# Routing by lists, gathered expert rows and accumulating scatters in place of sorted rows and a final gather

## The chip, the core and the metric

The kernel runs on one core of one Trainium2 chip. The metric is device microseconds (us) of one execution. Three executions of the kernel before took 2338.42, 2341.18 and 2348.57 us, a median of 2341.18 us. The profile was taken in a fourth execution.

## The reference

The input x has 6250 tokens (rows) of 512 numbers, and a graph of 100,000 edges. One layer is computed:

```python
xn = layernorm(x)
x  = x + gnn(xn, edges) + linear_attention(xn)     # 16 heads
y  = layernorm(x)
logits = y @ Wg                                    # 8 experts
top_logits, top_idx = top_k(logits, 2)
w  = softmax(top_logits)                           # two weights per token
x  = x + sum over the two experts e of w_e * (silu(y @ W1[e]) @ W2[e])
```

W1[e] is 512 x 256 and W2[e] is 256 x 512. The change lies behind the first addition and, for the preparation of the expert weights, beside it.

## The kernel before

The tokens lie in 49 tiles of 128 rows. The five engines run programs of their own and meet through semaphores; there are barriers between the program's blocks. Everything is written out by hand: the order of an engine's instructions is the order of the code, and a wait on an engine holds all that stands behind it on that engine.

The blocks in order: edges and degrees (to about 190 us), the edge sums with the q, k and v products (to about 1217 us), `mix`, `route`, `experts`. The first two are not touched.

`mix` goes over the 49 tiles with stages of different tiles interleaved by `staggered`. GpSimd (POOL) multiplies q by the sum of k (`times_k`), adds a bias (`add_bias`) and adds the results into acc, the layer's new x (`add_up`). VectorE (DVE) makes low parts, the division and the sums. SyncE (SP) loads q and x and stores each finished tile into a DRAM tensor x2_rows.

`route` goes over 7 chunks of 7 tiles. DVE normalises the tiles, TensorE (PE) turns them and multiplies by the gate, DVE picks the two best experts in small steps and counts each token's place among the rows of its expert. POOL then scatters each tile twice by indirect DMA (L483) into sorted_rows, where every expert has a region of its own. After the last chunk DVE computes which pairs of tiles (256 rows) exist, waits for all scatters and replaces the places (L732).

`experts` goes over the pairs of tiles, expert by expert. The inputs put 1869, 1588, 1495, 1438, 1824, 1452, 1522 and 1312 tokens on the eight experts, which makes 53 pairs. For a pair PE turns its 256 rows (`turn`, L128), multiplies by W1 (`product`, L138, into ps_h) and by W2 (ps_y), each product in three parts of high and low halves. ScalarE (ACT) makes silu and high parts, DVE low parts (s_tlo, x_tlo). In PE's order the first product of pair g comes first, then the turning of pair g + 1's rows, then pair g's second product. SP loads the rows of pair g + 2 as soon as the rows of g + 1 are turned, and stores y into expert_rows. POOL splits the weights of a later expert into high and low parts (L832, L836) when an expert is done. When all pairs are stored, POOL gathers for each tile the two result rows of each token from expert_rows (L866), DVE multiplies and adds them to x (L978), and ACT stores the tile into the output.

## Time and profile before

| | us |
|---|---|
| median of three runs | 2341.18 |
| the profiled execution's own time | 2341.49 |
| its span, first to last instruction | 2339.8 |
| `mix` ends (last moments on DVE) | 1617.4 |
| `route` ends (DVE's L732) | 1776.9 |
| PE's last product of the experts ends | 2179.3 |

The profile's page gives busy shares over the whole span: PE 77%, DVE 57%, POOL 54%, ACT 26%. These are means over stages with different limits. In the slices of 58.5 us, PE is busy at eight to nine tenths for most of the span, falls to two tenths in two slices around 1700 us and to nothing in the last two, while POOL and the DMA engines are busy there. The granted clock of PE is at 9 tenths or more except in slices 22, 30 and 31 and the last three, where it goes down to 5 tenths. The rows further down are read like this: a timeline has one line for an instruction (or several merged, with xN), with its start, its duration, its engine, its line and what it writes and reads; in square brackets stands how long its engine was idle before it and what ended that.

### The profile page before, as it was taken

To read this page: it belongs to the slowest core of one execution; us is meant where nothing else is said; L and a number is where in the kernel's file an instruction comes from. 1 tells how busy PE (TensorE), PEld (TensorE's weight loads), DVE (VectorE), ACT (ScalarE), POOL (GpSimd) and SP (SyncE) were. 2 spreads that over 40 slices of the span, in tenths; PEclk is the share of its full clock that TensorE was granted. 3 is DMA by queue.
4 is the path that set the end of the run, shared out by engine and by line. 5 is a ranking of instruction groups with operands and counts; after the bars stand their busy time and mean duration, and the time that the engine had idled before them with its cause. 6 is when DMAs were issued, how large, how long until landed. Compare 5 with 4: busy or idle time off the path is not lost. (4 is left out here: it accounts for less than half of the span.)

```text
span 2339.8 us, 40611 instructions
## 1 busy us (share of the span) xinstructions
PE 1798.0 (77%) x9801; PEld 1313.5 (56%) x9802; DVE 1330.5 (57%) x2746; ACT 598.9 (26%) x1090; POOL 1254.9 (54%) x1220
## 2 busy tenths in 40 slices
PE   2770788889899999999997999997922999999200
PEld 1660455555555555555655777776612888878200
DVE  3788444444444555555556999996631444454454
ACT  0754111111111111111112222222611666656100
POOL 0211777777777777777773555554674111120475
PEclk9999999999999999999998999999965999999655
DMA  4305777777777777777773333332475666655687
GB/s 157 130 0 220 229 233 235 231 233 233 235 234 232 230 233 231 233 233 234 233 218 118 113 111 108 108 110 88 157 278 197 205 198 201 202 170 188 207 272 233
DMA packets 181016, 451.16 MB, mean 193 GB/s; under 512 B 24845, under 2 KB 25870, under 8 KB 180986
## 3 DMA queue, kind: packets, MB, share of 16 engines
q0 software_dynamic: 80128, 263.26, 37.4%
q1 hardware_dynamic: 80418, 149.13, 19.1%
q10 hardware_dynamic: 20440, 38.45, 4.4%
q8 instruction: 9, 0.15, 0.0%
q14 instruction: 21, 0.17, 0.0%
HBM read 339.11 MB, written 111.63 MB: 193 GB/s over the span
## 5 line engine op out<-in xcount | busy, mean ns | idle before, releaser
L1448 POOL DMA_INDIRECT gathered<-gather_table,src_col x784 | 755.3, 963 | 288.3 <-issue 228.0
L1480 PE MATMUL ps_sum<-gathered,one_hot 128*128 128x512 f16 x1952 | 456.9, 381 | 88.4 <-DMA gathered<-gather_table,src_col 50.9
L1562 DVE TENSOR_SCALAR one_hot<-iota,tile_start,dst_col 128x128 bf16 x976 | 247.7, 338 | 241.3 <-issue 241.3
L1480 PEld LDWEIGHTS ps_sum<-gathered,one_hot 128*128 x1952 | 175.5, 98 | 330.5 <-issue 147.1
L1550 DVE TENSOR_TENSOR acc<-acc,ps_sum x245 | 168.6, 688 | 249.6 <-PE ps_sum L1480 247.5
L138 PE MATMUL ps_qv<-w_qkv_thi,xn_tlo 128*128 128x512 f32 x392 | 171.8, 438 | 0.0
L243 POOL TENSOR_TENSOR acc<-proj_t,g 128x512 f32 (+1 forms) x49 | 63.5, 1296 | 169.8 <-DVE g L361 169.8
L138 PE MATMUL ps_qv<-w_qkv_thi,xn_thi 128*128 128x512 f32 x392 | 153.9, 393 | 0.0
L138 PE MATMUL ps_qv<-w_qkv_tlo,xn_thi 128*128 128x512 f32 x392 | 153.2, 391 | 0.0
L965 DVE TENSOR_TENSOR s_tlo<-s,s_thi 128x256 fp32r<-128x256 f32 x106 | 70.2, 668 | 131.8 <-ACT s_thi L929 131.8
L483 POOL DMA_INDIRECT sorted_rows<-acc,place x98 | 95.8, 978 | 49.5 <-issue 29.6
L866 POOL DMA_INDIRECT chosen<-expert_rows,place_now x98 | 101.9, 1040 | 37.2 <-issue 20.7
L978 DVE SCALAR_TENSOR_TENSOR x_e<-chosen,top_w,x_e 128x512 f32 (+1 forms) x98 | 74.0, 756 | 78.8 <-DMA chosen<-expert_rows,place_now 71.5
L128 PE MATMUL ps_x_e<-ident,rows 128*128 128x128 f32 x432 | 57.8, 278 | 77.3 <-DMA rows<-sorted_rows 77.3
L1524 ACT ACTIVATE q<-ps_qv 128x512 f32<-128x512 f32 x49 | 29.3, 598 | 285.0 <-PE ps_qv L138 285.0
L128 PEld LDWEIGHTS ps_x_e<-ident,rows 128*128 128x128 f32 x432 | 49.8, 144 | 77.6 <-DMA rows<-sorted_rows 77.6
L138 PEld LDWEIGHTS ps_qv<-w_qkv_thi,xn_tlo 128*128 128x128 f32 x392 | 74.2, 189 | 27.9 <-DVE xn_tlo L1577 5.8
L1531 ACT COPY v<-ps_qv 128x512 f32<-128x512 f32 x49 | 28.8, 587 | 237.7 <-PE ps_qv L138 237.7
L138 PE MATMUL ps_k<-w_qkv_thi,xn_tlo 128*128 128x512 f32 x196 | 86.1, 440 | 0.0
L1529 ACT ACTIVATE k<-ps_k 128x512 f32<-128x512 f32 x49 | 29.3, 597 | 220.8 <-PE ps_k L138 220.8
L138 PEld LDWEIGHTS ps_qv<-w_qkv_thi,xn_thi 128*128 128x128 f32 x392 | 73.8, 188 | 17.0
L138 PEld LDWEIGHTS ps_qv<-w_qkv_tlo,xn_thi 128*128 128x128 f32 x392 | 74.1, 189 | 14.9
(305 smaller groups left out, 4194.1 us busy)
## 6 DMA issues: line engine op xcount, KB each, us to landing
rows<-sorted_rows SPq DMA_DIRECT2D x55, 512.0 KB, 3.7
expert_rows<-y SPq DMA_DIRECT2D x53, 512.0 KB, 3.0
gathered<-gather_table,src_col POOLq DMA_INDIRECT x784, 3.8
q_rows<-q ACTq DMA_DIRECT2D x49, 256.0 KB, 3.9
proj_rows<-q_rows SPq DMA_DIRECT2D x49, 256.0 KB, 2.8
x_rows<-acc SPq DMA_DIRECT2D x49, 256.0 KB, 2.1
x_e<-x_rows SPq DMA_DIRECT2D x49, 256.0 KB, 3.2
x_rows_b<-in_x SPq DMA_DIRECT2D x48, 256.0 KB, 4.0
```

What stands on the lines that cost most here:

```text
L128: last = pe.transpose(out[:, c * P:(c + 1) * P], rows[:, c * P:(c + 1) * P], ident)
L138: last = pe.matmul(out, left[a][:, c, :], right[b][:, c, :], start=c == 0 and a == 1, stop=c == chunks - 1 and a + b == 0)
L243: pool.tensor_tensor(acc[:, t, :], x_rows[b][:, :], g[b % 2][:, :], ALU.add).then_inc(x2_set, 1)
L483: pool.indirect_dma_start(sorted_rows, bass.IndirectOffsetOnAxis(place[:, t, n:n + 1], 0), acc[:, t, :], None).then_inc(scattered, 16)
L866: pool.indirect_dma_start(chosen[n % 4][:, k, :], None, expert_rows, bass.IndirectOffsetOnAxis(place_now[n // 4][:, n % 4, k:k + 1], 0)).t ...
L965: dve.tensor_tensor(s_t[1][:, f, :], s[:, f, :], s_t[0][:, f, :].bitcast(F32), ALU.subtract).then_inc(s_lo_set, 1)
L978: dve.scalar_tensor_tensor(x2[:, t, :], chosen[b][:, k, :], top_w[:, k, bass.ds(t, 1)], x2[:, t, :], ALU.mult, ALU.add).then_inc(done, 1)
L1448: pool.indirect_dma_start(ring[:, g, e, :, :].rearrange("p a d -> p (a d)"), None, table, bass.IndirectOffsetOnAxis(src_col[:, at:at + 1], ...
L1480: last = pe.matmul(ps_sum[:, half, :], one_hot[:, half, e, :], ring[:, g, e, part, :], start=e == 0 and part == 0, stop=e == GE - 1 and pa ...
L1524: act.activation(q[:, :], ps_qv[:, :], ACT.Relu).then_inc(q_set, 1)
L1550: dve.tensor_tensor(acc[:, window, :], acc[:, window, :], ps_sum[:, before % 2, :], ALU.add).then_inc(pair_added, 1)
L1562: last = dve.tensor_scalar(one_hot[:, half, e, :], iota[:, :], start, dst_col[:, bass.ds(at * GE + e, 1)], ALU.add, ALU.is_equal)
```

## The change

- The expert weights are split in `mix`. SP loads a quarter of an expert's weights per tile, ACT copies the high part, POOL subtracts the low part, SP stores both into DRAM tensors w1_parts and w2_parts; 32 such units stand behind the ordinary work of the first 32 tiles. `mix` stores its tiles into the output itself instead of x2_rows.
- `route` scatters nothing. The normalised chunk with two more columns per row (the first weight and a term for the second) is stored in order into token_rows, 514 numbers per row. After the last chunk DVE builds two lists from one-hot matrices, in 6 batches of 19 columns that PE multiplies: take_from (which token's row stands at each place of the sorted order) and add_to (which output row its result belongs to). The one-hot matrices have 114 x 19 and 128 x 19 numbers of 2 bytes per partition.
- `experts` gathers the 128 rows of each half of a pair from token_rows by indirect DMA on POOL (`take`), weights the results when they leave PSUM, and adds each half to the output by an indirect DMA that accumulates (`add`). An `add` of pair g waits for both of pair g - 1. There are two result buffers y for the first 48 pairs, which are written out one by one on POOL with fixed index columns. The remaining 5 run in a loop, with the index columns copied by DVE into take_now and add_now and one result buffer. Split weights are loaded by SP. The last stage (L866, L978, the store by ACT) is gone.

The diff, cut to its core:

```diff
--- before.py
+++ after.py
-        w_gnn, b_gnn, w_proj, b_proj):
...
 
 
...
@@ -167,6 +185,8 @@
         q_t = [[sb(f"q_t{b}{n}", [P, C, P], F32R) for n in ("hi", "lo")] for b in (0, 1)]
...
+                def store_unit(e, b):
+                    sp.wait_ge(w_second, 4 * e + b + 1)
+                    to = (w1_parts, w2_parts)[b % 2]
+                    sp.dma_start(to[bass.ds(e, 1), :, :, b // 2, :].rearrange("e p a f -> p (e a) f"), w_two[b % 2][:, :, :].bitcast(F32)
+                                 ).then_inc(w_two_stored[b % 2], 16)
+
+                def store_and_load(e, b):
+                    store_unit(e, b)
+                    if b < 2:
+                        load_unit(e, b + 2)
+                    elif not isinstance(e, int) or e < NEXP - 1:
+                        load_unit(e + 1, b - 2)
+
+                sp.wait_ge(weight_lo_set, C + 1)
+                for b in (0, 1):
+                    load_unit(0, b)
+                staggered(sp, (4, load_q), (3, load_x), (0, store), first=store_and_load, turns_of_first=NEXP)
                 sp.wait_ge(x2_stored, 16 * NT)
...
+                def low_unit(e, b):
+                    pool.wait_ge(w_first, 4 * e + b + 1)
+                    pool.tensor_tensor(w_two[b % 2][:, 1, :], w_raw[b % 2], w_two[b % 2][:, 0, :].bitcast(F32),
+                                       ALU.subtract).then_inc(w_second, 1)
...
+                def high_unit(e, b):
+                    n = 2 * e + b // 2
+                    act.wait_ge(w_raw_loaded[b % 2], 16 * n + 16)
+                    act.wait_ge(w_two_stored[b % 2], 16 * n + 16)
+                    act.copy(w_two[b % 2][:, 0, :], w_raw[b % 2]).then_inc(w_first, 1)
...
-                    for n in (0, 1):
-                        pool.indirect_dma_start(sorted_rows, bass.IndirectOffsetOnAxis(place[:, t, n:n + 1], 0),
-                                                acc[:, t, :], None).then_inc(scattered, 16)
...
+                for k in range(BATCHES):
+                    pe.wait_ge(hot_built, 2 * k + 2)
+                    pe.wait_ge(hot_coded, k + 1)
+                    for s in range(BATCH_COLS):
+                        last = pe.matmul(ps_list[:, 0:2 * TILES], in_hot[k % 2][:, :, s],
+                                         coded[k % 2][:, :, :, s].rearrange("p a t -> p (a t)"),
+                                         start=k == 0 and s == 0, stop=k == BATCHES - 1 and s == BATCH_COLS - 1)
+                    last.then_inc(hot_used, 1)
...
+                for k in range(BATCHES):
+                    act.wait_ge(hot_built, 2 * k + 1)
+                    act.activation(coded[k % 2][:, 0, :, :].rearrange("p t s -> p (t s)"),
+                                   tile_hot[k % 2][:, :, :].rearrange("p t s -> p (t s)"), ACT.Copy,
+                                   scale=row_one[:, 0:1]).then_inc(hot_coded, 1)
...
+                def weigh(k):
+                    to = rows[k % 3]
...
+                    run([lambda: dve.tensor_copy(to[:, :, D], first_w[:, :])])
+                    dve.tensor_copy(to[:, :, D + 1], second_w[:, :]).then_inc(weighed, 1)
...
+                for k in range(BATCHES):
...
+                    if k >= 2:
+                        dve.wait_ge(hot_used, k - 1)
+                    dve.tensor_tensor(tile_hot[k % 2], number[:, 0:TILES, :], of(tile_h, TILES), ALU.is_equal
+                                      ).then_inc(hot_built, 1)
+                    dve.tensor_tensor(in_hot[k % 2], number, of(in_tile_h, P), ALU.is_equal)
+                    dve.wait_ge(hot_built, 2 * k + 1)
+                    dve.tensor_tensor(coded[k % 2][:, 1, :, :], tile_hot[k % 2], of(code_h, TILES), ALU.mult
+                                      ).then_inc(hot_built, 1)
...
+                step(dve.tensor_copy(code_f, ps_list[:, TILES:2 * TILES]))
...
+                step(dve.tensor_scalar(take_from[:, 0:TILES], found, 1.0, None, ALU.subtract))
...
-                def load_and_store(g):
-                    sp.wait_ge(x_turned, 2 * g + 4)
-                    settle(sp)
-                    load(g + 2)
-                    for n in (0, 1):
-                        sp.wait_ge(y_set[n], g + 2)
-                    sp.dma_start(expert_rows[bass.ds(g * 2 * P, 2 * P), :].rearrange("(t p) d -> p t d", p=P),
-                                 y[:, :, :]).then_inc(y_stored, 16)
...
+                for e in range(2, NEXP):
+                    sp.wait_ge(weights_used, e - 1)
+                    for to, of in ((w1_t, w1_parts), (w2_t, w2_parts)):
+                        sp.dma_start(to[e % 2][:, :, :, :].bitcast(F32).rearrange("p a c f -> p (a c f)"),
+                                     of[e].rearrange("p a u f -> p (a u f)")).then_inc(w_loaded[e % 2], 16)
...
+                def take(g, index):
+                    for n in (0, 1):
+                        if not isinstance(g, int) or g > 0:
+                            pool.wait_ge(x_turned, 2 * g + n - 1)
+                            pool.wait_ge(weighed, 2 * g + n - 1)
+                            settle(pool)
+                        pool.indirect_dma_start(rows[n][:, :], None, token_rows,
+                                                bass.IndirectOffsetOnAxis(index[:, n:n + 1], 0)
+                                                ).then_inc(rows_loaded[n], 16)
+
+                def add(g, index, half):
+                    for n in (0, 1):
+                        pool.wait_ge(y_set[n], g + 2)
+                        if n == 0 and (not isinstance(g, int) or g > 0):
+                            for m in (0, 1):
+                                pool.wait_ge(added[m], 16 * g)
+                        settle(pool)
+                        pool.indirect_dma_start(out, bass.IndirectOffsetOnAxis(index[:, n:n + 1], 0),
+                                                y[:, half, n, :], None, compute_op=ALU.add).then_inc(added[n], 16)
+
+                for g in (0, 1):
+                    take(g, take_from[:, 2 * g:2 * g + 2])
+                for g in range(SURE):
+                    take(g + 2, take_from[:, 2 * g + 4:2 * g + 6])
+                    add(g, add_to[:, 2 * g:2 * g + 2], g % 2)
+                with pool.Fori(SURE, pairs_of(pool)) as g:
+                    pool.wait_ge(index_set, 2 * (g - SURE) + 1)
+                    take(g + 2, take_now)
+                    pool.wait_ge(index_set, 2 * (g - SURE) + 2)
+                    add(g, add_now, 0)
+                count = pairs_of(pool)
+                for n in (0, 1):
+                    pool.wait_ge(added[n], 16 * count)
+                    pool.wait_ge(rows_loaded[n], 16 * count + 32)
                 settle(pool)
...
             def _(pe):
                 def turn_rows(g):
-                    pe.wait_ge(rows_loaded, 16 * g + 16)
                     for n in (0, 1):
-                        turn(pe, ps_x[n], rows[:, n, :], ident[:, :]).then_inc(x_turned, 1)
...
+                def start_pair(g, late=False):
+                    for n in (0, 1):
+                        dve.wait_ge(rows_loaded[n], 16 * g + 16)
+                        settle(dve)
+                        weigh(g, n)
+                    if late:
+                        dve.tensor_copy(take_now[:, :], take_from[:, bass.ds(2 * g + 2, 2)]).then_inc(index_set, 1)
+                    for n in (0, 1):
+                        low_x(g, n)
...
+                with dve.Fori(SURE, pairs_of(dve)) as g:
+                    pair(g, late=True)
...
+                        dve.wait_ge(added[n], 16 * g)
+                    settle(dve)
+                    dve.tensor_copy(add_now[:, :], add_to[:, bass.ds(2 * g, 2)]).then_inc(index_set, 1)
+                    last_y(g, 0)
```

On POOL, the program's end before: the last gathers of result rows, in a loop over tiles (chosen is the buffer, place_now the copied index columns).

```order
L860 COPY place_now<-place 128x8
L872 REGISTER_ALU
L866 DMA chosen<-expert_rows,place_now 128x512 [waits place_copied,combined]
L866 DMA chosen<-expert_rows,place_now 128x512
L863 REGISTER_ALU
L866 DMA chosen<-expert_rows,place_now 128x512 [waits combined]
L866 DMA chosen<-expert_rows,place_now 128x512
```

On POOL, the start of `experts` now: gathers of rows and additions onto the output take turns, pair by pair.

```order
L933 DMA rows<-token_rows,take_from 128x514 x2
L933 DMA rows<-token_rows,take_from 128x514 [waits x_turned_e,weighed_e] x4
L944 DMA out<-y,add_to 6250x512 [waits y_set0]
L944 DMA out<-y,add_to 6250x512 [waits y_set1]
L933 DMA rows<-token_rows,take_from 128x514 [waits x_turned_e,weighed_e] x2
L944 DMA out<-y,add_to 6250x512 [waits added1,y_set0,added0]
L944 DMA out<-y,add_to 6250x512 [waits y_set1]
```

Every pair now has four indirect DMAs on POOL, all in one queue, and the gathers for the pair after next stand ahead of the additions of this one.

On DVE, the end of `route` before: the new places, and the wait for all scatters.

```order
L723 TENSOR_TENSOR all_mark<-all_picks,shift 128x392 [waits end_step]
L724 TENSOR_REDUCE moved<-all_mark 128x49 [waits end_step]
L725 CAST old_place<-place 128x98 [waits end_step]
L726 TENSOR_TENSOR new_place<-old_place,moved 128x98 [waits end_step]
L729 TENSOR_SCALAR top_w<-squashed 128x49 [waits squashed_set,end_step]
L730 TENSOR_SCALAR top_w<-squashed 128x49
L732 CAST place<-new_place 128x98 [waits scattered]
```

On DVE, the same place now: the last steps on places, then the batches of one-hot matrices (they lie in the room of acc; hot_used is PE's answer).

```order
L843 CAST tile_h<-tile_f 128x114 [waits route_step]
L844 SCALAR_TENSOR_TENSOR in_tile_f<-tile_f,all_place 128x114 [waits route_step]
L846 CAST in_tile_h<-in_tile_f 128x114 [waits route_step]
L856 TENSOR_TENSOR acc<-acc,tile_h 128x2166 [waits root_set_d,route_step]
L858 TENSOR_TENSOR acc<-acc,in_tile_h 128x2432
L860 TENSOR_TENSOR acc<-acc,code_h 128x2166 [waits hot_built]
L856 TENSOR_TENSOR acc<-acc,tile_h 128x2166
L858 TENSOR_TENSOR acc<-acc,in_tile_h 128x2432
L860 TENSOR_TENSOR acc<-acc,code_h 128x2166 [waits hot_built]
L856 TENSOR_TENSOR acc<-acc,tile_h 128x2166 [waits hot_used]
```

The wait for the scatters is gone from DVE, and 18 large operations on 2-byte numbers (three in each of 6 batches) have come, of which those from the third batch on wait for PE.

On POOL, one tile of `mix` now (before, the same rows without L300): a subtraction of weights stands behind each addition.

```order
L286 TENSOR_TENSOR qk<-proj_rows,k_all 128x512 [waits den_step]
L290 TENSOR_TENSOR proj_t<-proj_t,b_proj_rows 128x512 [waits x_loaded_c0]
L296 ISA [waits g_set]
L296 TENSOR_TENSOR acc<-proj_t,g 128x512
L300 TENSOR_TENSOR w_two<-gnn_raw,w_two 128x512 [waits w_first]
```

The three operations of the next tile have moved back by one operation on POOL.

## Rows read from the trace of the kernel before

**Rows 1.** Stretches: engine busy us (x instructions), PEclk, DMA share, GB/s

```profile
1718.90:1776.90 58.00, 0.00 (x0) 0.00 (x0) 8.63 (x35) 0.00 (x0) 42.61 (x45) 0.50 0.75 278
1776.90:1808.30 31.40, 11.90 (x54) 10.55 (x55) 7.29 (x9) 8.42 (x13) 9.79 (x8) 0.59 0.57 193
1808.30:2179.30 371.00, 355.19 (x2305) 313.67 (x2303) 170.56 (x260) 229.46 (x416) 47.20 (x32) 0.98 0.60 193
2179.30:2339.80 160.50, 0.06 (x2) 0.00 (x0) 74.66 (x99) 0.00 (x0) 105.99 (x111) 0.51 0.78 246
```

**Rows 2.** One line, the last stage's gathers: duration ns min/median/max, landing us

```profile
L866 POOL DMA_INDIRECT chosen<-expert_rows,place_now x98: 944/954/1476, 2185.4 to 2326.5; - x98
DMA to landing us min/median/max: 3.4/4.6/5.5
```

**Rows 3.** Timeline, last row scatter on POOL and DVE's step behind it: start, us

```profile
1773.96 0.96 POOL L483 DMA_INDIRECT sorted_rows<-acc,place  x1 [0.30 <-issue]
...
1776.69 0.21 DVE L732 CAST place<-new_place 128x98 int32<-128x98 f32 x1 [48.33 <-DMA sorted_rows<-acc,place]
```

**Rows 4.** Timeline, PE in one pair of the experts: start us, us

```profile
1937.91 1.04 PE L128 MATMUL ps_x_e<-ident,rows 128*128 128x128 f32 x8
...
1941.60 0.28 PE L138 MATMUL ps_h<-x_thi,w_0lo 128*128 128x256 f32 x1
...
1944.47 1.04 PE L128 MATMUL ps_x_e<-ident,rows 128*128 128x128 f32 x8
```

**Rows 5.** Timeline, DVE and ACT in the same pair

```profile
1945.52 0.43 DVE L965 TENSOR_TENSOR s_tlo<-s,s_thi 128x256 fp32r<-128x256 f32 x1 [1.01 <-ACT s_thi L929]
...
1947.08 0.59 ACT L934 COPY y<-ps_y 128x512 f32<-128x512 f32 x1 [0.62 <-PE ps_y L138]
...
1948.48 0.69 DVE L971 TENSOR_SCALAR y<-ps_y 128x512 f32<-128x512 f32 x1 [1.18 <-PE ps_y L138]
```

**Rows 6.** Chain of waits at a change of expert: start us, us, what

```profile
2094.98 0.12 PE ps_mark_e L907 x2
...
2106.40 3.05 PE ps_h L138 x24
```

**Rows 7.** Timeline, POOL at the same change of expert

```profile
2097.47 4.88 POOL L836 TENSOR_TENSOR w_1lo<-w_raw,w_1hi 128x1024 fp32r<-128x1024 f32 x2 [0.18 <-POOL w_1hi L832]
```

**Rows 8.** Timeline, the experts' start

```profile
1785.25 1.99 ACT L915 CAST w_0hi<-w_raw 128x1024 fp32r<-128x1024 f32 x2 [68.12 <-PEq L438]
...
1793.10 0.58 PE L138 MATMUL ps_h<-x_thi,w_0lo 128*128 128x256 f32 x1 [1.40 <-DVE x_tlo L953]
...
1802.81 1.97 PE L128 MATMUL ps_x_e<-ident,rows 128*128 128x128 f32 x8 [5.27 <-DMA rows<-sorted_rows]
```

**Rows 9.** Timeline, DVE in the routing: the wait per chunk, the closing steps

```profile
1704.06 0.22 DVE L638 COPY logits<-ps_gate 128x56 f32<-128x56 f32 x1 [3.43 <-PE ps_gate L521]
...
1718.85 0.16 DVE L686 COPY total<-ps_total 128x8 f32<-128x8 f32 x1
...
1725.14 0.57 DVE L723 TENSOR_TENSOR all_mark<-all_picks,shift 128x392 f32<-128x392 f32 x1
```

**Rows 10.** One line, DVE's one-hots of the degrees: duration ns min/median/max

```profile
L1317 DVE TENSOR_TENSOR src_rows<-number,dst_in_tile x25: 1210/1225/2322, 49.4 to 170.6; 128x2048 bf16<-128x2048 bf16 x25
```

**Rows 11.** Timeline, PE counting degrees

```profile
99.73 1.75 PE L1189 MATMUL ps_deg<-one_hot_hi,src_rows 128*128 128x49 bf16 x16 [0.44 <-DVE one_hot_hi L1317]
```

**Rows 12.** Timeline, POOL and DVE in one tile of the mixer

```profile
1449.32 1.30 POOL L233 TENSOR_TENSOR qk<-proj_rows,k_all 128x512 f32<-128x512 f32 x1
...
1449.63 1.02 DVE L342 TENSOR_SCALAR den_eps<-den 128x16 f32<-128x16 f32 x1
...
1450.58 1.29 POOL L237 TENSOR_TENSOR proj_t<-proj_t,b_proj_rows 128x512 f32<-128x512 f32 x1
...
1450.97 1.45 DVE L346 TENSOR_TENSOR proj_rows<-proj_rows,den_inv 128x512 f32<-128x512 f32 x1
```

**Rows 13.** Timeline, the program's last instruction

```profile
2331.32 1.54 DVE L978 SCALAR_TENSOR_TENSOR x_e<-chosen,top_w,x_e 128x512 f32<-128x512 f32 x2 [2.14 <-DMA chosen<-expert_rows,place_now]
```

587 lines of the change are left out of this document (298 added, 289 removed).

## The prediction, made before the changed kernel was run

> **What bounds the kernel now.** I read the page's slices first, then the stretches, then the chain of waits in each, then timelines. The slices show two places without PE. The stretches give them sizes [rows 1]. From 1718.9 to 1776.9 PE and ACT do nothing, DVE works 8.6 us of 58, and POOL issues scatters: DVE stands 48.33 us before L732 until the last has landed [rows 3]. From 2179.3 to 2339.8, 160.5 us, PE does nothing again and POOL gathers 98 times [rows 2]. Between them the experts take 371.0 us with PE busy for 355. Their pair of tiles has a period of 6.56 us, from one turning of rows (1937.91) to the next (1944.47), the first product 2.87 us ahead of it [rows 4]. At a change of expert the next pair's first product comes 11.42 us after the mark (2094.98 to 2106.40) instead of 6.56 [rows 6], while POOL's weight splitting runs [rows 7]; the chain holds six such places, 4.9 us each. So the routing's end and the last stage wait for POOL's transfers, and the middle for PE.
>
> The sum is made against the profiled execution's 2341.5 us (span 2339.8), which is the median of the runs within 0.02%.
>
> **The mixer: 0, at worst +42.** POOL gets 32 subtractions of about 1.3 us, each behind an addition, and the next two operations of the tile come 1.3 us later. DVE's small addition at 1449.63 lasts 1.02 us and ends with POOL's operation (1449.32 + 1.30); its multiplication at 1450.97 lasts 1.45 and ends 0.55 us after POOL's next one (1450.58 + 1.29) [rows 12]. Put one operation further in front, and the same two DVE instructions meet the end of an operation at the same two times; the third now reaches to about 1453.1, under operations of DVE that showed no such lengthening. So I take 0. If DVE instead waits for one more whole operation, it is 32 x 1.3 = 42 us. ACT's extra copies and SP's extra transfers have a whole tile of slack, since loads run three and four tiles ahead.
> The rule in the Trainium skill, SBUF — State Buffer, section "Who interferes with whom", is that GpSimd shares a port pair with VectorE, and that an instruction that has it blocks the other until it ends. It says the same as the rows on the two waits, and it speaks against this edit: by it alone every added operation could be waited for, and the sum would end 42 us higher.
>
> **Routing: 7.5 less.** What DVE does per chunk grows by four small steps; before each chunk's picks it waits about 3.4 us for PE [rows 9], and they fit into that. From 1718.85 (`total`) to 1776.90 (the end of L732) are 58.0 us [rows 3, 9]. In their place stand: five steps of weights that nothing covers in the last chunk and 31 small steps up to the batches, 36 at 0.2 (0.16 and a wait), 7.2 us; four wide ones at 0.57, 2.3 us [rows 9]; the batches; 13 steps behind them, 3 us. A batch costs DVE 2166 + 2432 + 2166 numbers at 1225 ns per 2048 [rows 10], 4.05 us. PE has 19 products of 128 loaded and 228 moving columns; 16 with 128 and 49 took 1.75 us [rows 11], which scales by columns to 0.22 each and 4.2 a batch. Clock: the granted 0.50 in that stretch [rows 1] is the lower of the two levels (1.2 GHz), with PE standing still; there a batch would take 8.4. I take the middle, 6.3, six times 38 us; the bounds are 28 (DVE's 24.3 and a last batch) and 54. Sum 50.5, so 7.5 less, between -17 and +9.
> The rows of the old one-hots are 16 numbers long, the new ones 19, an odd count. The Trainium skill, Vector Engine (DVE) Microarchitecture Reference, section "5.1 Performance modes — why throughput varies by op and dtype", lets a pair of 2-byte numbers span two rows of odd length; then the 4.05 us stand. No row here has odd rows; if pairs broke there, DVE would take 8.1 a batch, which lies within the 54.
>
> **The start of the experts: 4.4 less.** The block begins at 1785.25, and the first product of pair 0 at 1793.10 [rows 8]. Two gathers issued 1.26 us apart (0.96 and 0.30 idle [rows 3]) with 4.6 us to land [rows 2] are there at about 1791.6; turning, copies and low parts as before lead to 1794.0. Pair 1's rows then land under pair 0, and the wait of 5.27 us before their turning [rows 8] goes.
>
> **The pairs: 3.6 less.** Six splits go, 6 x 4.9 = 29 us. What is late next is the gather. Count from the end of a pair's first product, where the turning starts (1944.47). The second low part of s ends at 1945.95 [rows 5], 1.48 later; DVE's two new weight operations behind it cost 0.4 (my estimate, twice the small step); only then may POOL gather, one half, and 1.26 us later the other: 3.14 after the mark. It lands L later. From there PE needs its period less the half of the turning that is past (6.56 - 0.4 = 6.16) to the same mark two pairs on. So two periods are 9.30 + L. L has the bounds 3.4 and 5.5 and the median 4.6 [rows 2]: periods of 6.56 (PE is slower than the 6.35), 7.40 and 6.95. I take 6.95 for the 52 periods behind pair 0: 361 us. Weights: SP loads 2.1 MB six times into the same DMA engines; at 246 GB/s [rows 1] that is 8.5 us, in which a pair's two gathers may take another 1.07 us each; half of six times 2.1 is 6 us. 367 against 371.
> Behind the gathers POOL's additions wait. An `add` needs both of the pair before landed; the loop is A + 0.1 + 1.26, with A from the issue of the second addition to its landing. No row has an accumulating transfer. Below, a plain scatter landed in 2.73 us (1773.96 to 1776.69) [rows 3]; above, a slowest gather and such a scatter one after the other, 8.2. A random read of the same size from DRAM is the nearest row: 4.6 [rows 2], loop 5.96, hidden by 6.95. With 8.2 the period is 9.56, +136 us. Behind a waiting `add` stands the gather for the pair after next; POOL's four issues need 5.0 us of the 6.95, so it has 1.9 to spare. In the last five pairs DVE also copies indices between landing and result: A + 1.6, 6.2, hidden as well. The result copies of ACT and DVE keep their 0.6 and 0.7 us [rows 5].
>
> **The tail: 151.4 less.** In place of 160.5 us [rows 1]: the last result copy 0.9, the issue 0.1, A of 4.6, and the end. From the last DVE operation (2332.86) [rows 13] to the end were 6.9 us with a store in them; I take half, 3.5. Together 9.1.
>
> **Sum.** 0 - 7.5 - 4.4 - 3.6 - 151.4 = -166.9, so 2341.5 - 166.9 = 2175 us (rounded).
>
> **Rivals.** (1) The additions set the pace: A between 5.6 (from there the loop is longer than 6.95) and 8.2. At A = 7 the period is 8.36, +73, 2248 us; at 8.2, 2311. For it: each must fetch and write back the row, and its queue also holds the gathers. Against it: the plain scatter's 2.73. (2) The mixer stretches by 42: 2217 us. For it speaks that DVE already waits for POOL's end twice a tile [rows 12]; against it the order of times above. (3) Slower than before: the additions take so long that everything stands behind them in POOL's queue. From A = 8.8 (period 10.1, 52 x 3.2 = +166) the whole gain is gone; at 11 (a gather and a write both at the slowest gather's 5.5) the period is 12.4, +281, 2456 us. Only the absence of any such row speaks for it. (4) The list is no shorter than the scatters and PE's clock stays at the lower level into the experts: some 15 us, inside the range.
>
> **Chances.** The sum's case 0.65, with its own range 2144 (period 6.56, list at 28, no weight bursts) to 2215; rival 1 0.17; rival 2 0.10; rival 3 0.06; an end near the old time by rival 1 at its worst, 0.02. The range for 8 in 10 goes from 2144 to 2270: it holds the sum's case, rival 2 and the lower half of rival 1. Half a percent is about 12 us, what these runs can tell from no change: faster 0.92, same 0.02, slower 0.06.
>
> **What would show it.** The stretch without PE between the last chunk and the experts is 45 to 60 us and holds 18 DVE operations of 1.3 to 1.4 us; PE's turning waits for a DMA on rows by 0.2 to 0.8 us a pair; the wait of POOL before L944 is for y, not for an addition; DVE's low parts of s keep 0.43 us at changes of expert; the program ends within 12 us of PE's last product; DVE's two lengthened operations in a tile of the mixer keep 1.0 and 1.45 us. The prediction is wrong if an addition lands later than 5.6 us, if a gather of 514 numbers takes POOL or the queue much longer than one of 512, or if the mixer's tiles grow.

## The result and the profile after

The changed kernel takes 2276.84 us (median of four executions, 2273.55 to 2277.89) against 2343.5 us for the kernel before, a ratio of 0.9713 with a 95% interval of 0.9688 to 0.9739. It is faster by 67 us, where 167 had been forecast, and lies 7 us above the range. The profiled execution took 2273.55 us, with a span of 2271.8.

The stretches of the changed kernel (columns as in [rows 1]; the list, the start of the experts, the experts, the tail):

```profile
1728.20:1791.50 63.30, 46.72 (x114) 15.91 (x114) 35.00 (x67) 12.61 (x6) 0.00 (x0) 0.50 0.09 29
1791.50:1800.30 8.80, 2.25 (x9) 1.45 (x9) 1.83 (x4) 1.95 (x3) 3.63 (x4) 0.50 0.28 69
1800.30:2256.30 456.00, 385.22 (x2348) 331.77 (x2348) 177.92 (x379) 180.20 (x372) 274.62 (x211) 0.94 0.75 149
2256.30:2271.80 15.50, 0.15 (x3) 0.04 (x2) 0.92 (x2) 0.00 (x0) 3.21 (x2) 0.57 0.38 63
```

The tail of 160.5 us without PE has become 15.5, and the stretch around the list 63.3 where the scatters stood for 58.0. The experts take 456.0 us instead of 386.2 (from 1793.10 [rows 8] to 2179.3), with PE busy for 385. Set against the sum's steps, the profiled execution is 98.9 us longer than 2174.6:

| stretch | by the sum | measured | difference |
|---|---|---|---|
| up to the mixer's last moments (1616.73 before) | 1616.73 | 1620.88 | +4.2 |
| from there to the routing's first step | 2.8 | 7.4 | +4.5 |
| the chunks, to `total` | 99.3 | 99.9 | +0.7 |
| the list, `total` to its end | 50.5 | 63.3 | +12.8 |
| from there to the first product | 17.1 | 8.8 | -8.3 |
| first to last product of the experts | 377.3 | 456.0 | +78.7 |
| behind PE's last product | 9.1 | 15.5 | +6.4 |

The 377.3 are the 386.2 of before less the 5.3 and the 3.6 of the sum. Four fifths of the miss are in the pairs. There, counted from one result of ACT to the next, 52 periods take 447.3 us (1807.73 to 2255.07): 41 ordinary ones 7.61 us each, the six at a change of expert with a load of weights 15.1, the last five 8.92. The sum had 6.95 throughout and 6 us for all weight loads.

POOL's additions in the changed kernel: how long the issue holds POOL (ns min/median/max), and how long from the issue to the landing, when the semaphore reports the data there:

```profile
L944 POOL DMA_INDIRECT out<-y,add_to x96: 1574/1622/1857, 1810.0 to 2217.1; - x96
...
DMA to landing us min/median/max: 4.6/5.1/9.5
```

POOL in two ordinary pairs (start us, us):

```profile
2184.90 1.59 POOL L944 DMA_INDIRECT out<-y,add_to  x1 [0.30 <-DVE weight L1034]
2186.79 1.03 POOL L933 DMA_INDIRECT rows<-token_rows,take_from  x1 [0.30 <-issue]
2188.12 0.97 POOL L933 DMA_INDIRECT rows<-token_rows,take_from  x1 [0.30 <-issue]
2190.99 1.72 POOL L944 DMA_INDIRECT out<-y,add_to  x1 [1.89 <-DMA out<-y,add_to]
2193.01 1.58 POOL L944 DMA_INDIRECT out<-y,add_to  x1 [0.30 <-PE ps_x_e L146]
```

The second addition of a pair is issued at 2184.90. Two gathers follow, then POOL stands 1.89 us until both additions have landed, and issues the next pair's first one at 2190.99 and second one at 2193.01: a loop of 6.09 + 2.02 = 8.11 us. The prediction's loop was A + 0.1 + 1.26 = 5.96. The landing is 5.1 at the median instead of 4.6, from there 0.92 us pass before POOL goes on instead of 0.1 (0.92 to 0.93 in all 34 such waits), and the first addition's issue takes 2.02 with its gap instead of 1.26.

One change of expert, POOL, SP and PE:

```profile
1863.30 1.02 POOL L933 DMA_INDIRECT rows<-token_rows,take_from  x1 [0.30 <-issue]
...
1863.62 0.88 SPq L922 DMA_DIRECT2D w_t<-w_parts  x2
...
1870.84 1.12 PE L146 MATMUL ps_x_e<-ident,rows 128*128 128x128 f32 x4 [4.21 <-DMA rows<-token_rows,take_from]
...
1873.24 1.12 PE L146 MATMUL ps_x_e<-ident,rows 128*128 128x128 f32 x4 [1.29 <-DMA rows<-token_rows,take_from]
```

SP issues the 2.1 MB of a later expert's weights at 1863.62, 0.3 us behind the gather. PE, which waits for those rows, turns the first half at 1870.84 and the second at 1873.24: the first gather took 7.5 us to land, not 4.6. PE had stood 4.2 us by then, and its granted clock went to 0.50, the lower level (1.2 GHz), from 1869.3 to 1876.1: four turning products took 1.12 us there and 0.66 two pairs earlier, so a part of a burst's price is the clock. Two waits add this up over the experts (total us, times, longest):

```profile
POOL out L944 <- DMA out<-y,add_to: 68.2, 34, 3.0
PE ps_x_e L146 <- DMA rows<-token_rows,take_from: 64.8, 48, 6.0
```

### The profile page after: what moved, and what is told of

Read it like the earlier page. It is cut to its first block and busy times, and to the rows that moved or that the text cites. A ratio compares the mean times of both kernels' runs of the same rounds, so it can differ in the third digit from the quotient of the medians.

```text
span 2271.8 us, 39741 instructions
## 1 busy us (share of the span) xinstructions
PE 1866.2 (82%) x9913; PEld 1339.7 (59%) x9916; DVE 1291.0 (57%) x2823; ACT 550.6 (24%) x1031; POOL 1331.0 (59%) x1226
## 5 line engine op out<-in xcount | busy, mean ns | idle before, releaser
L933 POOL DMA_INDIRECT rows<-token_rows,take_from x100 | 99.6, 996 | 215.9 <-POOLq L526 149.4
L944 POOL DMA_INDIRECT out<-y,add_to x96 | 155.3, 1618 | 104.7 <-DMA out<-y,add_to 68.2
L156 PE MATMUL ps_h<-x_thi,w_t 128*128 128x256 f32 x848 | 162.4, 285 | 1.4 <-DVE x_tlo L1041 1.4
L156 PE MATMUL ps_y<-w_t,s_thi 128*128 128x512 f32 x424 | 141.6, 417 | 0.0
L156 PEld LDWEIGHTS ps_h<-x_thi,w_t 128*128 128x128 f32 x848 | 135.3, 190 | 4.1 <-DVE x_tlo L1041 1.8
L156 PE MATMUL ps_h<-x_tlo,w_t 128*128 128x256 f32 x424 | 120.0, 283 | 0.0
L146 PEld LDWEIGHTS ps_x_e<-ident,rows 128*128 128x128 f32 x432 | 49.9, 150 | 98.9 <-DMA rows<-token_rows,take_from 91.8
L1059 DVE TENSOR_TENSOR s_tlo<-s,s_thi 128x256 fp32r<-128x256 f32 x106 | 44.9, 426 | 107.6 <-ACT s_thi L1010 107.6
L156 PEld LDWEIGHTS ps_y<-w_t,s_thi 128*128 128x128 f32 x424 | 86.6, 204 | 18.2
L1068 DVE TENSOR_SCALAR y<-ps_y,weight 128x512 f32 (+1 forms) x53 | 39.8, 751 | 96.7 <-PE ps_y L156 84.8
L156 PE MATMUL ps_y<-w_t,s_tlo 128*128 128x512 f32 x212 | 94.5, 446 | 0.0
```

Of the source, the lines that this page charges most:

```text
L146: last = pe.transpose(out[:, c * P:(c + 1) * P], rows[:, c * P:(c + 1) * P], ident)
L156: last = pe.matmul(out, left[a][:, c, :], right[b][:, c, :], start=c == 0 and a == 1, stop=c == chunks - 1 and a + b == 0)
L933: pool.indirect_dma_start(rows[n][:, :], None, token_rows, bass.IndirectOffsetOnAxis(index[:, n:n + 1], 0)).then_inc(rows_loaded[n], 16)
L944: pool.indirect_dma_start(out, bass.IndirectOffsetOnAxis(index[:, n:n + 1], 0), y[:, half, n, :], None, compute_op=ALU.add).then_inc(added ...
L1059: dve.tensor_tensor(s_t[1][:, f, :], s[:, f, :], s_t[0][:, f, :].bitcast(F32), ALU.subtract).then_inc(s_lo_set, 1)
L1068: dve.tensor_scalar(y[:, bass.ds(half, 1), 1, :].rearrange("p a d -> p (a d)"), ps_y[1][:, :], weight[:, bass.ds(2 * g + 1, 1)], None, ALU ...
```

## The experiments

All periods are counted as above, in one profiled execution of each kernel; times are medians. The kernel before, run beside them, took 2342.6 to 2344.75. The diffs are cut to the lines that matter, and some lines are shortened.

| kernel | us | ratio to before, 95% | ordinary | change | last five | 52 periods |
|---|---|---|---|---|---|---|
| changed | 2276.84 | 0.9688 to 0.9739 | 7.61 | 15.1 | 8.92 | 447.3 |
| plain scatters | 2220.92 | 0.9444 to 0.9499 | 6.93 | 12.3 | 7.24 | 394.2 |
| two targets | 2225.51 | 0.9464 to 0.9519 | 7.02 | 11.3 | 8.41 | 397.7 |
| no weight loads | 2250.67 | 0.9563 to 0.9634 | 8.05 | 8.1 | 8.88 | 423.0 |
| four row buffers | 2271.48 | 0.9654 to 0.9721 | 7.73 | 13.0 | 10.28 | 446.1 |
| cut weight loads | 2263.43 | 0.9640 to 0.9679 | 8.20 | 9.5 | 8.81 | 437.2 |
| wait at changes only | 2237.05 | 0.9524 to 0.9556 | 7.22 | 11.8 | 8.58 | 409.8 |
| that, and row buffers | 2210.98 | 0.9411 to 0.9445 | 7.12 | 8.1 | 9.38 | 387.3 |
| that, and cut loads | 2200.12 | 0.9373 to 0.9405 | 6.90 | 7.1 | 9.27 | 372.2 |
| queue and layout | 2291.53 | 0.9760 to 0.9799 | 7.70 | 14.1 | 8.93 | 444.9 |
| list by columns | 2262.65 | 0.9632 to 0.9662 | 7.67 | 14.3 | 8.92 | 445.0 |
| all edits | 2181.02 | 0.9291 to 0.9316 | 6.70 | 8.7 | 6.61 | 359.8 |

"That" is the wait at changes only; "and cut loads" has all three edits.

### What sets the pairs

Three theories stood: A, the additions' loop; Q, the gather, late in POOL's queue behind the additions and with one buffer of rows; B, the bursts of weights.

**Plain scatters.**

```diff
-    y[:, half, n, :], None, compute_op=ALU.add).then_inc(added[n], 16)
+    y[:, half, n, :], None).then_inc(added[n], 16)
```

> The additions are plain scatters here (a row is written and nothing added, so sums over the two experts of a token are left out); order, waits and weight loads stay. Changed kernel: 41 ordinary pairs 7.61 us, six at a change of expert 15.1, five late ones 8.9; an accumulating issue holds POOL 1.62 us and lands 5.1 us after it. Theory A (the additions' landing and issue set the ordinary period): the issue falls to about 1.0 us and the landing to about 2.7, ordinary pairs go to 6.6 to 7.0, late ones to about 7.5, together some 30 to 45 us, 2230 to 2245 us. Theory Q (the gather, queued late on POOL with only one buffer of rows, sets it): the gather starts at most 1.3 us earlier a pair, ordinary pairs about 7.0 to 7.3, 2250 to 2260. Theory B (the weight loads at the six changes of expert): changes stay near 15, under 10 us in all from them.

The same line in this kernel:

```profile
L944 POOL DMA_INDIRECT out<-y,add_to x96: 984/997/1232, 1810.2 to 2169.4; - x96
...
DMA to landing us min/median/max: 2.7/3.0/9.9
```

The issue falls from 1.62 to 1.00 us and the landing from 5.1 to 3.0, and 56 us go, more than A expected: ordinary pairs come to 6.93, next to the sum's 6.95 (with gathers that land in 3.5 us and not in 4.6, so the closeness is luck), late ones to 7.24, and the changes, which B had left at 15, to 12.3. This prices the accumulation, but moves POOL's queue and the loop at once.

**Two targets.**

```diff
-    if n == 0 and g > 0: wait for both additions of pair g - 1
-    indirect_dma_start(out, ...).then_inc(added[n], 16)
+    indirect_dma_start((out, other)[g % 2], ...).then_inc(added[g % 2][n], 16)
```

> Additions of even pairs go to the output, those of odd pairs to a second array that is never added in (their share of the output is left out), so an addition waits only for the pair two before, and POOL does not stand before it for a landing. Issues stay 1.6 us each. Theory A: POOL's 68 us of waiting for landings go, ordinary pairs fall from 7.6 to about 6.9, some 30 us, 2240 to 2250. Theory Q: POOL's four issues of a pair (2 x 1.3 + 2 x 1.9 = 6.4 us) stay in one queue and the gather still comes after the turning; ordinary pairs 7.3 to 7.6, under 12 us, 2262 to 2274. Theory B: the six changes stay at 14 to 16 us.

POOL in one and a half pairs of it (two gathers between 1956 and 1959 left out):

```profile
1952.52 1.63 POOL L949 DMA_INDIRECT other<-y,add_to  x1 [0.30 <-DVE y L1078]
1954.45 1.59 POOL L949 DMA_INDIRECT other<-y,add_to  x1 [0.30 <-issue]
...
1959.25 1.63 POOL L949 DMA_INDIRECT out<-y,add_to  x1 [0.30 <-issue]
```

The issues take what they took, and only the wait is gone: from one pair's first addition to the next are 6.73 us (1952.52 to 1959.25), and 51 us of the whole time go, more than the some 30 that A had expected and far from Q's 12. The ordinary pairs give 24 of them (7.61 to 7.02), as A had it; the six changes give 23 (15.1 to 11.3), which no theory had. So the wait for the landing is what the ordinary pairs stood for. That the changes gain because gathers no longer stand in POOL's queue behind a waiting addition is likely, but was not tested by itself.

**No weight loads.**

```diff
-    for to, of in ((w1_t, w1_parts), (w2_t, w2_parts)):
-        sp.dma_start(to[e % 2] ..., of[e] ...).then_inc(w_loaded[e % 2], 16)
+    sp.sem_inc(w_loaded[e % 2], 32)
```

> Experts 2 to 7 use the weights of experts 0 and 1 (their 2.1 MB loads are left out, so their outputs are others). Theory B: the six pairs at a change of expert fall from 15.1 to about 7.6 us, 45 us, and gathers land in at most 6 us: about 2229 us. Rival (the change itself costs PE, by its marker product, its register loads or its clock): they stay at 13 to 15 us, 2265 to 2277. Prediction's own term for the loads: 6 us, 2268.

POOL in it (one gather left out):

```profile
1940.43 1.58 POOL L942 DMA_INDIRECT out<-y,add_to  x1 [0.30 <-PE ps_x_e L146]
1942.31 1.02 POOL L931 DMA_INDIRECT rows<-token_rows,take_from  x1 [0.30 <-issue]
...
1946.44 1.62 POOL L942 DMA_INDIRECT out<-y,add_to  x1 [1.83 <-DMA out<-y,add_to]
1948.37 1.58 POOL L942 DMA_INDIRECT out<-y,add_to  x1 [0.30 <-PE ps_x_e L146]
```

The changes of expert fall to 8.1 us as B expected, but the whole gains 26 us, not 45: the ordinary pairs rise from 7.61 to 8.05, to the bare loop of the additions (1940.43 to 1948.37 is 7.94). In the changed kernel the additions catch up while PE waits at a change, so the pairs behind one are short (6.6 to 7.6 us) and only later ones reach 8. So of the 7 us by which the pair at a change is longer than the loop, some two fifths are given back; a burst's own price is 26 / 6 = 4.3 us.

**Four row buffers.**

```diff
-    rows = [sb(f"rows{n}", [P, ROW], F32) for n in (0, 1)]
+    rows = [sb(f"rows{n}", [P, 2, ROW], F32) for n in (0, 1)]
-    take(g + 2, ...); add(g, ...)
+    take(g + 3, ...); add(g, ...)      # behind the landing of the gather before
```

> Rows have two buffers a half, and POOL issues the gather of a pair one pair earlier (each gather still after the one before it has landed); all else as in the changed kernel. Theory Q: PE's 89 us of waiting for rows go nearly all; ordinary pairs fall to the additions' loop of 7.1 to 7.3, changes of expert from 15.1 to about 9 to 11 (the additions there land in 9.5), some 45 us, 2225 to 2235. Theory A: ordinary pairs stay at 7.5 to 7.6 because POOL stands before an addition anyway; only the changes of expert gain, 20 to 30 us, 2245 to 2255. If neither: within 10 us of 2277.

```profile
DVE y L1080 <- DMA out<-y,add_to: 131.0, 36, 6.4
POOL out L946 <- DMA out<-y,add_to: 96.0, 42, 5.7
...
ACT y L1027 <- DMA out<-y,add_to: 79.2, 29, 10.0
```

Neither theory's number came: 5 us were gained. The ordinary pairs stay at 7.73, so Q falls as the reason for their length; the changes gain 2.1 us each, and the last five lose 1.4 each (the first of them takes 16.1). The waits move: now ACT and DVE stand for the additions before they write y (79 and 131 us), and POOL for 96 instead of 68. A gather that is issued earlier gains next to nothing while the additions keep their loop.

**Cut weight loads.** Each 1 MB load in four of 256 KB, one behind the other's landing.

```diff
+    for n in range(4):
+        sp.dma_start(to[:, these], of[:, these]).then_inc(piece_loaded, 16)
+        sp.wait_ge(piece_loaded, 16 * pieces)
```

> The changed kernel with each 1 MB weight load cut into four of 256 KB, each issued when the one before has landed, so that the same 2.1 MB of an expert come over some 30 us instead of 10. Without the loads the kernel took 26 us less. If it is their burst that delays the gathers and additions of one pair, most of the 26 come back: 2252 to 2262 us, changes of expert at 9 to 11 us instead of 15.1. If it is the bytes, however spread, 2270 to 2277, the delay moved into the ordinary pairs (8.0 and more).

13 us came, just short of the better case: changes of expert fall to 9.5 us. Ordinary pairs rise to 8.20, which had been named as a sign of the other case; but without stalls at the changes they stand at the loop's 8.05 anyway, so this sign does not tell the two apart. Cutting the loads alone gave back half of the bursts' 26 us.

### Removing the waits

**Wait at changes only.** DVE writes a number per pair that says how many landings must be there: those of the pair before where an expert begins, else fewer than are there anyway. POOL loads it.

```diff
+    least = pool.value_load(need[0:1, g:g + 1])
-    pool.wait_ge(added[m], 16 * g)
+    pool.wait_ge(added[1 - half][m], least)
```

> All additions on the one output; POOL loads a number per pair and stands for the landing of the pair before only where a pair is the first of its expert (within an expert no row is met twice). Theory A (the additions' loop, 8.0 us where nothing else stalls): as with two targets, ordinary pairs at about 7.0, changes at 11 to 12, 2225 to 2235 us. Rival: additions to one array delay each other even without POOL's wait (same memory), landings over 6 us and ordinary pairs at 7.5 and more, 2255 to 2275. The number's load may cost POOL 0.1 to 0.5 us a pair, 5 to 25 us at the most.

```profile
POOL out L969 <- DMA out<-y,add_to: 24.8, 19, 5.4
```

Where POOL had stood 68.2 us for landings it stands 24.8, 19 times. 40 us go, 12 fewer than with two targets: ordinary pairs are 7.22 and not 7.02. The rival, additions to one array that delay each other, falls: they land in 5.0 us at the median, 5.1 before. For the 12 us the waits that stay are the likely cause: the longest stand at changes of expert (up to 5.4 us). The load of the number does not show: before a pair's first addition POOL is idle for 0.30 us at the median, as with two targets. A run that separates the two was not made. The Trainium skill, DMA: Bandwidth & Descriptors, section "Rules for kernel authors", says why some wait must stay: an accumulating transfer reads its destination and writes it later, and what another one writes there in between is lost. No run here shows such a loss.

**With two buffers of rows, and with cut loads.** The edits above, added to the wait at changes only.

> The wait at changes of expert only, and two buffers of rows a half; weight loads uncut. The wait alone gave 2237 us, all three edits 2200. If the gather's lead is what matters once the wait is gone, ordinary pairs come to 6.6 to 6.9 here and the burst is hidden behind the second buffer: 2202 to 2212 us. If the cut loads carried it, 2225 to 2235, changes of expert still at 10 to 12.

> The wait at changes of expert only, two buffers of rows a half with gathers one pair earlier, and weight loads in four pieces, together. If POOL's issues are what is left (2 x 1.3 + 2 x 1.93 = 6.5 us a pair, 0.1 to 0.5 more for the loaded number), ordinary pairs come to 6.6 to 7.0 and changes to 8 to 9: 2180 to 2205 us. If the gathers land later and later because four transfers are in flight at once, ordinary pairs stay at 7.0 to 7.3 and the whole at 2205 to 2225.

The buffers bring 26 us now, where alone they brought 5, and the cut loads another 11. With the buffers alone beside the wait, a burst is not hidden: its stall stands one pair later, 9.8 us in the mean for the pair behind a change, which the table counts among the ordinary ones (hence 7.12) and the last five, so 8.1 in the column "change" flatters that run. With all three, PE waits for gathered rows 8.4 us in all (64.8 before):

```profile
PE ps_x_e L146 <- DMA rows<-token_rows,take_from: 8.4, 14, 1.1
```

The 52 periods take 372.2 us, near the prediction's 367, but not by its reason: its 6.95 was the loop of a gather issued behind the turning, and here the gathers are issued a pair ahead. Both times lie where they were expected.

### Ahead of the experts

**Queue and layout.** Two lines show where the mixer started late; before, POOL's first multiplication stood at 1254.45, and the routing's first step waited 2.13 us (kernel before):

```profile
1254.45 2.49 POOL L233 TENSOR_TENSOR qk<-proj_rows,k_all 128x512 f32<-128x512 f32 x2 [12.25 <-DMA proj_rows<-q_rows]
```

```profile
1619.56 0.25 DVE L584 TENSOR_TENSOR half_a_d<-x_stats 128x49 f32<-128x49 f32 x1 [2.13 <-PEq L192]
```

And in the changed kernel:

```profile
1261.22 2.48 POOL L286 TENSOR_TENSOR qk<-proj_rows,k_all 128x512 f32<-128x512 f32 x2 [22.53 <-DMA proj_rows<-q_rows]
```

```profile
1620.88 0.69 DVE L432 BATCH_NORM_STATS2 x_stats<-acc 128x6 f32<-128x512 f32 x1 [1.59 <-POOL acc L296]
1628.26 0.24 DVE L688 TENSOR_TENSOR half_a_d<-x_stats 128x49 f32<-128x49 f32 x1 [6.68 <-PEq L214]
```

SP now waits for DVE's low parts ahead of the first row loads, because the weights share their buffer. The 6.68 us are the last tile's store (changed kernel: SP's store and its next instruction, and the stretch of the transfer, columns as in [rows 1]):

```profile
1620.76 0.27 SPq L240 DMA_DIRECT2D out<-acc  x1
1627.76 0.39 SPq L530 DMA_DIRECT2D gate<-in_L_ffn_Wg  x1
```

```profile
1621.50:1627.00 5.50, 0.00 (x0) 0.00 (x0) 0.08 (x1) 0.00 (x0) 0.00 (x0) 0.50 0.13 39
```

Both kernels wait for that store. It went to x2_rows with 128 rows and landed in 2.0 us; into the output it has the 106 rows that are left of 6250, and its transfer ends 6.2 us behind the issue, at 39 GB/s and a DMA share of 0.13, as much as two of the sixteen engines make (0.13 x 16, an estimate). The list in the changed kernel, PE's whole stretch (columns as in [rows 1]) and two of the three operations of one batch on DVE:

```profile
1741.50:1788.20 46.70, 46.68 (x114) 15.87 (x114) 20.07 (x17) 10.51 (x5) 0.00 (x0) 0.50 0.00 0
```

```profile
1749.46 1.35 DVE L856 TENSOR_TENSOR acc<-acc,tile_h 128x2166 f16<-128x2166 f16 x1 [4.13 <-PE ps_x L639]
1750.72 1.49 DVE L858 TENSOR_TENSOR acc<-acc,in_tile_h 128x2432 f16<-128x2432 f16 x1
```

PE is busy throughout, 46.70 / 114 = 0.41 us a product at a granted clock of 0.50, and DVE waits for it about 4 us a batch.

```diff
-    sp.wait_ge(weight_lo_set, C + 1); load_unit(0, 0); load_unit(0, 1)
     ... the first loads of q and x ...
+    sp.wait_ge(weight_lo_set, C + 1); load_unit(0, 0); load_unit(0, 1)
-    coded: "p (a n s) -> p a n s"
+    coded: "p (s a n) -> p s a n"
```

> Two edits ahead of the experts. First, SP issues the first weight loads of the mixer behind its first loads of rows instead of ahead of them: the mixer started 4.6 us late behind that wait, so 4 us come back. Second, the list's coded numbers stand contiguous for PE's moving side (they were read with a step of 19). A product of the list takes 0.41 us at a granted clock of 0.50. If the step makes it slow, it falls to 0.2 to 0.3, a batch from 7.75 us to 5 to 6 (DVE and ACT then write with a step, which may cost them up to 1 us a batch), 10 to 15 us in all. If only the lower clock makes it slow, it keeps 0.38 to 0.42 and nothing is gained. Together 2258 to 2263 by the first, 2272 by the second.

```profile
1743.50 3.41 PE L643 MATMUL ps_x<-acc 128*128 128x228 f16 x19 [24.02 <-DVE acc L864]
...
1744.64 10.01 ACT L674 ACTIVATE acc<-acc,row_one 128x2166 f16<-128x2166 f16 x1 [2.36 <-DVE acc L860]
1745.67 10.05 DVE L864 TENSOR_TENSOR acc<-acc,code_h 128x2166 f16<-128x2166 f16 x1
```

The queue's edit did what was expected: the first moments are at 1278.8 instead of 1285.6, `total` at 1721.6 instead of 1728.2. PE's 19 products fall to 3.41 us, 0.18 each (3.83 in the next batch, 0.20 each, at a granted clock of 0.50 as before). But ACT's and DVE's writes with a step of 228 numbers, which run at the same time, take 10 us each where they had taken 2.10 and 1.34, not one more; a batch has 12.3 us and the whole is 15 us slower.

The Trainium skill, Advanced Engine Details and Errata, section "SBUF Cachelines", has lines of 16 bytes and a penalty where each access falls on another line. A step of 19 numbers of 2 bytes is 38 bytes, one of 228 is 456; the three engines' times (0.41 us for 0.20, 10.0 for 2.10, 10.0 for 1.34) agree with it.

**List by columns.** SP's order as in the run before; DVE writes contiguous and reads one operand again and again.

```diff
-    tile_hot: "p (n s) -> p n s";  number[p, n, s] == tile_h[s]
+    tile_hot: "p (s n) -> p s n";  number[n] for all s == tile_h[s] for all n
```

> The changed kernel with SP's weight loads behind its first row loads (4 us, seen as an earlier start of the list before) and with the list's tables laid out column of tokens by column of tokens: every operation of DVE and ACT writes contiguous numbers, and reads one of its operands with a step of zero. PE's batch is to take 3.4 to 3.9 us as with the other layout. If DVE reads a repeated number at the speed it had (1.35 to 1.5 us for 2166 and 2432 numbers), the six batches take about 4.3 us each instead of 7.75, and 20 us go: 2250 to 2256 us. If the repeat halves its speed (2.3 to 2.6 us an operation), a batch takes 7.1 and about 3 us go besides the 4: 2267 to 2272.

```profile
1740.34 2.41 DVE L862 TENSOR_TENSOR acc<-acc,tile_h 128x2166 f16<-128x2166 f16 x1
...
1742.66 2.68 DVE L864 TENSOR_TENSOR acc<-acc,in_tile_h 128x2432 f16<-128x2432 f16 x1
```

```profile
1747.70:1751.50 3.80, 3.77 (x19) 2.70 (x19) 3.80 (x2) 1.47 (x1) 0.00 (x0) 0.50 0.00 0
```

PE's batch is short: 3.77 us for 19 products, 0.20 each, at the same granted clock of 0.50 at which they had taken 0.41. So the step, and not the clock, made them slow. DVE's operations take 2.41 and 2.68 us instead of 1.34 and 1.49, and a batch 7.25 us, now DVE's: the second case. The list's 63.3 us become 60.0. The whole gained 14 us by the medians, more than the 4 and 3. The two profiled executions are 9.1 us apart (the changed kernel's is the fastest of its four, this one's the slowest): 4.4 ahead of `total`, 3.3 in the list, 2.3 in the pairs, 1.2 lost behind them. The rest is the spread between executions.

**All edits.** The last five pairs get the wait at changes, both result buffers and two index buffers too.

```diff
-    take_now, add_now = sb("take_now", [P, 2], I32), sb("add_now", [P, 2], I32)
+    take_now, add_now = sb("take_now", [P, 4], I32), sb("add_now", [P, 4], I32)
     ... and in the loop of the last pairs
+    if g % 2 == 0: body(g, 0, g // 2)
+    else: body(g, 1, g // 2)
```

> All edits together: the wait at changes of expert only, also in the last five pairs, which get both buffers of results and of indices, two buffers of rows a half, weight loads in four pieces, SP's order in the mixer, and the list laid out as in the run before. From 2200 us: 4 to 7 for SP's order, 3 to 20 for the list, 5 x 2 = 10 for the last pairs (9.27 to about 7.2 us each): 2163 to 2183 us.

It takes 2181.02 us, 96 us less than the changed kernel and 162 less than the kernel before: the fastest of all. The last pairs fall to 6.61 us, below the 7.2 expected. But at the end POOL is behind (start us, us):

```profile
2155.21 0.69 ACT L1067 ACTIVATE y<-ps_y,weight 128x512 f32<-128x512 f32 x1 [0.82 <-PE ps_y L158]
...
2162.87 1.58 POOL L986 DMA_INDIRECT out<-y,add_now  x1 [0.30 <-issue]
```

ACT's last result begins at 2155.21, POOL issues the last addition 7.7 us later, at 2162.87, it lands 5.5 us later, and the program ends at 2176.3, 21.1 us behind that result (16.7 in the changed kernel). Ordinary pairs are at 6.70, near PE's 6.56 [rows 4]; what is left is two changes of expert (12.75 and 10.69 us) and this end.

## Why the prediction was wrong, step by step

**The mixer: right in its size, wrong in its place.** A tile takes 7.14 us before and after, and the two lengthened operations keep their length, as forecast from [rows 12]:

```profile
1454.08 1.03 DVE L408 TENSOR_SCALAR den_eps<-den 128x16 f32<-128x16 f32 x1
...
1455.44 1.45 DVE L412 TENSOR_TENSOR proj_rows<-proj_rows,den_inv 128x512 f32<-128x512 f32 x1
```

The rule on the shared port from the Trainium skill (SBUF — State Buffer, "Who interferes with whom") would have made it 42 us; the two waits are there, and the added operation adds none. What was missed lies at the block's two ends, on SP: the wait ahead of the first loads (+4.2 us) and the slow store of the last tile (+4.5). The prediction looked at SP only for its slack within a tile.

**Routing.** The four steps per chunk were covered, as said (99.3 to 99.9 us). In the list the small steps (9.2 us to the first batch, for 9.5) and the closing ones (3.2 for 3) were right. The failed term is the batch on PE: 6.3 us had been taken as the middle of 4.2 and 8.4, and 7.8 came. The clock stayed at its lower level, and the middle had no row behind it. That the 0.44 us a product for that level are near the 0.41 measured is luck: the sum had no term for the step of 19 numbers, and contiguous products took 0.20 at this clock. Scaling [rows 11] by columns gave twice too much, and the step made up for it. With the bound of 54 us in place of 38 the batches' 50.8 were inside. DVE's 1.34 us for 2166 numbers agree with [rows 10], so the odd row length cost nothing, as the Trainium skill has it (Vector Engine (DVE) Microarchitecture Reference, "5.1 Performance modes — why throughput varies by op and dtype").

**The start of the experts.** The 8.35 us from the end of the routing's last step [rows 3] to the block's begin [rows 8] were carried over as if they belonged to any block's begin. Now 1.2 us stand there:

```profile
1791.24 0.22 DVE L877 TENSOR_SCALAR take_from<-acc 128x114 int32<-128x114 f32 x1
1792.65 1.13 POOL L933 DMA_INDIRECT rows<-token_rows,take_from  x1 [149.44 <-POOLq L526]
...
1800.29 0.58 PE L156 MATMUL ps_h<-x_thi,w_t 128*128 128x256 f32 x1 [1.40 <-DVE x_tlo L1041]
```

What had filled them stands in the kernel before on POOL's sequencer: the DRAIN that ends its part of the block (duration ns min/median/max, start us).

```profile
L438 POOLq DRAIN  x1: 8069/8069/8069, 1776.9 to 1776.9; - x1
```

Now POOL comes to that place at 1634.8, and its DRAIN of 8.46 us runs beside the other engines' work. The prediction had no term for it, so these 8.3 us are luck, and they hide two thirds of the 12.8 lost in the list. The gathers land as forecast (the first rows are used 3.6 us behind their issue).

**The pairs: the step that failed.** It is the sentence that the additions' loop of 5.96 us is hidden by 6.95. The loop is 8.0. Rival 1 named the additions as what sets the pace, with 0.17 of the chances, but made it hang on a landing of 5.6 us or more. The landing was 5.1, half a microsecond off, for which its formula gives a loop of 6.5, still hidden; so the sign named for it, a landing later than 5.6, stayed out while the loop set the pace. With the loop at 8.05 the rival's sum gives 2175 + 52 x 1.10 = 2232 us. What was left out is on POOL: an accumulating issue holds it for 1.62 us and not 0.96, and from landing to going on it takes 0.92, not 0.1. Behind it, "POOL's four issues need 5.0 us" was 6.5 (2 x 1.3 and 2 x 1.93), so the 1.9 us to spare were hardly there. The weights' term was mis-sized as well: 6 us, and 26 by the run without loads. These two terms are 57 + 20 us, and with the last five pairs (0.9 us over the loop each, 4.5) they make 82, for the 79 missed.

**The tail.** From the last addition's issue to the end are 12.1 us instead of 8.1, and the two additions stand 1.94 us apart:

```profile
2256.26 0.19 PE L992 MATMUL ps_mark_e<-ident 128*2 128x2 f32 x2
...
2257.74 1.63 POOL L944 DMA_INDIRECT out<-y,add_now  x1 [2.24 <-DVE add_now L1082]
2259.68 1.58 POOL L944 DMA_INDIRECT out<-y,add_now  x1 [0.30 <-issue]
```

The landing is 4.8 of the 12.1 us. What follows is again POOL's DRAIN:

```profile
L915 POOLq DRAIN  x1: 7011/7011/7011, 2264.6 to 2264.6; - x1
```

The prediction had halved the 6.9 us behind DVE's last operation [rows 13], an end with a store of ACT in it, to 3.5. The other 2.4 us of the miss stand ahead of that issue (3.4 us from PE's end, for 1.0).

**What would show it.** Of the signs named ahead, the 18 operations of DVE (12 of 1.34 us, six of 1.48), the 0.43 us of s_tlo (0.426 in the mean) and the mixer's tiles came true. The stretch behind the last chunk, in which PE multiplies for 46.7 us, is 63.3 us and not 45 to 60. The wait of POOL before its additions is for additions (68.2 us, 34 times) and not for y, PE's turning waits 64.8 / 53 = 1.2 us a pair and not 0.2 to 0.8, and the end comes 15.5 us behind PE's last product and not 12. The direction rested on the tail, and there 145 of the 151.4 us came.

## What to carry to other kernels

When a wait for a landing enters a loop, add up the whole loop: the issue of everything between two such waits, the landing, and the time until the waiting engine goes on; here the landing was the term least wrong. A stall and a queue behind it do not add: bursts that cost 7 us each in their own pair cost 4 in the whole, and buffers for gathers were worth 5 us with the wait and 26 without it. A layout has a step on one engine or on another; look at who reads and who writes it before choosing. And a sum by stages needs a term for what stands at a block's end, here a last store and POOL's DRAIN.

## What the runs showed of the hardware

An indirect DMA that accumulates held POOL for 1.62 us and landed 5.1 us after its issue; the same one as a plain scatter 1.00 and 3.0. POOL took up work 0.92 us after such a landing. POOL's DRAIN at a block's end took 8.07 us behind the scatters of the kernel before, and 7.0 to 8.7 us behind the last landing in the changed kernel and its variants; why, no run here shows. A product of PE with 228 moving columns of 2 bytes took 0.41 us with a step of 38 bytes at a granted clock of 0.50, the lower level (1.2 GHz), which stayed there through 46.7 us of products without a gap; contiguous it took 0.20 at the same clock. A store of 106 rows of 2 KB took 6.2 us at a DMA share of 0.13, one of 128 rows 2.0. Writing 2166 numbers of 2 bytes with a step of 456 bytes took DVE 10.0 us instead of 1.34 and ACT 10.0 instead of 2.10; an operand repeated along the inner dimension took DVE from 1.34 to 2.41 us.
